# A gated delta rule's triangular inverse in packed 64x64 blocks, and a recurrence that turns U and the state

**Trace summary.** How to read it: one execution, slowest core, us unless ns; L and a number is a source line. 1 busy time by engine, 2 the same in 40 slices (tenths; PEclk the granted TensorE clock), 3 DMA queues, 4 the chain that set the end, 5 groups by cost and what they waited for, 6 DMA issues and landing times. The chain is left out here.

```text
span 749.0 us, 14994 instructions
## 1 busy us (share of the span) xinstructions
PE 639.1 (85%) x4452; PEld 538.4 (72%) x4452; DVE 433.1 (58%) x1553; ACT 326.2 (44%) x847; POOL 190.0 (25%) x259
## 2 busy tenths in 40 slices
PE   3948999998939938999999999999999319999990
PEld 2536999895529935777777777777777319999990
DVE  6588333256505645876767676767676614656563
ACT  1643345113623414565555555555555005444440
POOL 0065972110534630000202020202020222434341
PEclk9978999999969977999999999999999759999995
DMA  7089000944026634000000000000000038585835
GB/s 230 22 154 208 6 0 0 186 69 141 29 89 192 196 111 105 1 1 1 16 0 14 0 14 0 14 0 14 0 14 0 15 100 251 168 281 165 289 116 169
DMA packets 67298, 63.35 MB, mean 85 GB/s; under 512 B 18284, under 2 KB 49009, under 8 KB 66992
## 3 DMA queue, kind: packets, MB, share of 16 engines
q1 hardware_dynamic: 63728, 56.39, 28.9%
q0 software_dynamic: 3520, 6.35, 2.5%
HBM read 43.75 MB, written 19.89 MB: 85 GB/s over the span
## 5 line engine op out<-in xcount | busy, mean ns | idle before, releaser
L1452 PEld LDWEIGHTS bank<-wide,t_PT 128*128 128x128 f32 x1024 | 131.7, 192 | 55.0 <-issue 47.5
L1452 PE MATMUL bank<-wide,t_PT 128*128 128x128 f32 x1024 | 136.8, 277 | 3.5 <-DVE X L1683 2.9
L1414 PE MATMUL bank<-wide,t_xq 128*128 128x512 f32 x260 | 135.1, 602 | 0.8 <-POOL t_xq L1379 0.8
L1525 ACT ACTIVATE t_PT<-bank 128x512 f32<-128x512 f32 x128 | 76.4, 597 | 126.8 <-PE bank L1467 126.8
L1544 DVE TENSOR_REDUCE t_nmx<-bank 128x1 f32<-128x512 f32 x130 | 89.5, 689 | 55.9 <-PE bank L1414 51.0
L1499 ACT ACTIVATE t_Pr<-bank,t_nmx 128x512 f32<-128x512 f32 x129 | 88.0, 682 | 4.5 <-DVE t_nmx L1544 4.5
L1268 POOL DMA_INDIRECT byrow<-e_y,e_dst x62 | 60.5, 976 | 91.5 <-DVE e_y L1236 75.4
L1221 DVE SCALAR_TENSOR_TENSOR e_hT<-bank,c,e_hg 128x128 f32<-128x128 f32 x156 | 43.9, 344 | 61.7 <-ACT e_hg L1192 60.0
L1467 PE MATMUL bank<-C,t_Pr 128*128 128x128 f32 x512 | 77.4, 274 | 0.3 <-ACT t_Pr L1499 0.3
L1129 PE MATMUL bank<-e_xT,e_W 128*128 128x128 f32 x496 | 70.7, 282 | 1.2 <-DMA e_W<-in_w1a 1.2
L1391 POOL DMA_INDIRECT slots<-t_rows,plan_i x28 | 27.0, 964 | 169.4 <-DVE plan_i L1671 163.0
(11 more groups left out here) (272 smaller groups left out, 988.2 us busy)
## 6 DMA issues: line engine op xcount, KB each, us to landing
slots<-fill SPq DMA_DIRECT2D x10, 1040.0 KB, 16.0
e_WG<-in_wgb SPq DMA_DIRECT2D x39, 256.0 KB, 3.2
e_W<-in_w1b SPq DMA_DIRECT2D x39, 256.0 KB, 4.0
e_W<-in_w1a SPq DMA_DIRECT2D x23, 256.0 KB, 3.4
e_xs<-slots SPq DMA_DIRECT2D x62, 65.0 KB, 3.0
w2a<-in_w2a SPq DMA_DIRECT2D x1, 2048.0 KB, 7.6
u<-in_w2b SPq DMA_DIRECT2D x1, 2048.0 KB, 9.7
e_back<-byrow SPq DMA_DIRECT2D x4, 512.0 KB, 6.6
```

Of the source, the lines that this page charges most:

```text
L1414: pe.matmul(BS[u % 4][:, :], xq[u // HEADS][:, :], Kq[:, hd, :], start=True, stop=True).then_inc(s_s, 1)
L1452: last = pe.matmul(BO[:, 0:D], PT[u % 2][:, t * P:(t + 1) * P], VW[:, u % HEADS, t, :], start=(t == 0), stop=(t == KT_N - 1))
L1525: act.activation(PT[u % 2][:, :], BT[u % 2][:, :], ACT.Copy).then_inc(s_pt, 1)
```

**Old kernel.**

| | us |
|---|---|
| median of 3 runs | 752.32 (751.63 to 754.21) |
| profiled execution | 750.84 |
| its span in the trace | 749.0 |
| TensorE busy in the span | 639.1 (85%) |
| VectorE, ScalarE, GpSimd busy | 433.1, 326.2, 190.0 |

**Computes.**

```python
def step(S, inp):
    q_t, k_t, v_t, a_t, b_t, g_t = inp
    Sk = jnp.einsum('bij,bj->bi', S, k_t)
    a = a_t[:, :, None]
    b = b_t[:, :, None]
    S_new = a * (S - b * (Sk[:, :, None] * k_t[:, None, :])) + b * (v_t[:, :, None] * k_t[:, None, :])
    o = jnp.einsum('bi,bij->bj', q_t, S_new) * g_t
    return (S_new, o)
```

**Patch.**

- The inverse up to level 5 consists of two 64x64 diagonal blocks a tile. They are kept packed, `TB` and `RB` of 128 x 64 a tile: partitions 0 to 63 hold the upper block and 64 to 127 the lower. Each product becomes two of 64x64 with 64 moving columns, one on the array's first quarter and one on its last, into the two partition halves of the same bank columns. Evictions and subtractions are 128 x 256 a group instead of 128 x 512.
- Blocks are turned by an ordinary product with an identity as the moving operand, instead of a transpose.
- The last level (6) forms only the upper right corner of `RI`: one 64x64 product from partitions 0 to 63 into 64 to 127, and one back. `RI` is then put together from `RB`, the negated corner and zeros. GpSimd no longer masks for it.
- `bgK` moves from GpSimd to VectorE, one group in each of levels 1 to 4; `EK` goes behind GpSimd's last mask.
- In the recurrence `UT` is a transpose of `U` and `S` one of `ST`. `U` of chunk g+1 is issued before the output of chunk g, the product `ZT` of chunk 0 is left out, and `S` has two buffers.

```diff
-                        dve.tensor_tensor(grp(RI, g), mid_col(ident, 4), t_a[:, :, :], ALU.subtract).then_inc(d_r0, 1)
+                        for h in HALVES:
+                            last = dve.tensor_tensor(grp(RB, g)[h, :, :], mid_col(C[h, IDENT, h], 4), t_a[h, :, h], ALU.subtract)
+                        last.then_inc(d_r0, 1)
...
-                            dve.tensor_tensor(grp(TI, g), grp(TI, g), quad(bank[4 + g][:, :]), ALU.subtract).then_inc(d_t, 1)
+                            dve.tensor_tensor(grp(TB, g), grp(TB, g), quad(bank[4 + g][:, 0:4 * H]), ALU.subtract).then_inc(d_t, 1)
+                        if lv <= CHUNKS:
...
+                            dve.tensor_tensor(grp(bgK, g), kv(g, 0), col(bd, g), ALU.mult)
+                    dve.memset(RI[H:P, :, 0:H], 0.0)
+                    dve.wait_ge(a_r, last_lv * 4)
+                    for g in range(CHUNKS):
+                        dve.tensor_copy(grp(RI, g)[0:H, :, 0:H], grp(RB, g)[0:H, :, :])
+                    for g in range(CHUNKS):
+
+                        dve.wait_ge(q_y, last_lv * 4 + g + 1 - 4)
+                        dve.tensor_scalar(grp(RI, g)[0:H, :, H:P], quad(bank[4 + g][0:H, 0:4 * H]), -1.0, None, ALU.mult)
...
-                    for lv in range(1, LEVELS):
+                    for lv in range(1, last_lv):
...
-                        if lv <= CHUNKS:
-
-                            g = lv - 1
-                            pool.wait_ge(d_kn, CHUNKS + 1)
-                            pool.tensor_tensor(grp(EK, g), kv(g, 0), last_col(dec[:, 1, 4 * g:4 * g + 4], P), ALU.mult)
-                            pool.tensor_tensor(grp(bgK, g), kv(g, 0), col(bd, g), ALU.mult)
+                    for g in range(CHUNKS):
+                        pool.tensor_tensor(grp(EK, g), kv(g, 0), last_col(dec[:, 1, 4 * g:4 * g + 4], P), ALU.mult)
...
+                    def blocks(dst, lhsT, rhs):
+
+                        for b in range(SEQS):
+                            for h in HALVES:
+                                last = pe.matmul(dst[h, b * H:(b + 1) * H], lhsT(b, h), rhs(b, h), start=True, stop=True)
+                        return last
+
+                    def turned(dst, src, g):
+
+                        return blocks(dst, lambda b, h: src[h, 4 * g + b, :], lambda b, h: C[h, IDENT, h])
...
-                    with pe.Fori(1, LEVELS) as lv:
+                    for lv in range(1, last_lv):
...
+                            blocks(bank[g], lambda b, h: AM[h, 4 * g + b, h], lambda b, h: TB[h, 4 * g + b, :]).then_inc(q_x, 1)
...
+                            blocks(bank[4 + g], lambda b, h: RB[h, 4 * g + b, :], lambda b, h: XL[h, 4 * g + b, 0:H]).then_inc(q_y, 1)
...
+                            turned(bank[g], TB, g).then_inc(q_r, 1)
+
+                    lo, hi = HALVES
...
+                            last = pe.matmul(bank[g][hi, b * H:(b + 1) * H], AT[lo, m, hi], TB[lo, m, :], start=True, stop=True)
+                        last.then_inc(q_x, 1)
...
+                            last = pe.matmul(bank[4 + g][lo, b * H:(b + 1) * H], XL[hi, m, 0:H], RB[hi, m, :], start=True, stop=True)
+                        last.then_inc(q_y, 1)
...
-                        mm4(bank[2], [(kvb(g, 1), at(RI, g))] + old_t).then_inc(c_ut, 1)
-                        if g < CHUNKS - 1:
-                            pe.wait_ge(c_ue, g + 1)
-                            mm4(bank[6], [(at(EK, g), at(U, g))]).then_inc(c_st, 1)
-                            mm4(bank[7], [(at(U, g), at(EK, g))]).then_inc(c_s, 1)
+                        turn4(bank[2], at(U, g)).then_inc(c_ut, 1)
...
                         pe.wait_ge(c_ute, g + 1)
-                        if g:
-                            pe.wait_ge(c_me, g)
                         mm4(bank[3], [(at(UT, g), at(QT, g))]).then_inc(c_m, 1)
                         if g < CHUNKS - 1:
-                            zt(g + 1)
-                        if g:
-                            project(g - 1)
+                            pe.wait_ge(c_ste, g + 1)
+                            if g:
+                                pe.wait_ge(c_se, g)
+                            turn4(bank[7], state).then_inc(c_s, 1)
+                            update(g + 1)
+                        if g < CHUNKS - 2:
+                            zt(g + 2)
                         pe.wait_ge(c_me, g + 1)
```

More of the change, by code:

```diff
@@ L38 @@
 LEVELS = 7
+H = P // 2
+HALVES = (slice(0, H), slice(H, P))
 ROW = 130
@@ L499, in build @@
             TI = s2("TI", [P, TILES, P])
+            TB = s2("TB", [P, TILES, H])
+            RB = s2("RB", [P, TILES, H])
             RI = s2("RI", [P, TILES, P])
@@ L502, in build @@
             kb, gQ, rla = TI, XL, AM
+            last_lv = LEVELS - 1
             d_kn = sem("b_kn")
@@ L565, in _ @@
                         dve.wait_ge(d_c, g + 1)
-                        dve.tensor_tensor(grp(RI, g), mid_col(ident, 4), t_a[:, :, :], ALU.subtract).then_inc(d_r0, 1)
+                        for h in HALVES:
+                            last = dve.tensor_tensor(grp(RB, g)[h, :, :], mid_col(C[h, IDENT, h], 4), t_a[h, :, h], ALU.subtract)
+                        last.then_inc(d_r0, 1)
                     chain.run(dve, dve.tensor_tensor(X[:, :, :], X[:, :, :], mid_col(bo_b[:, :], TILES), ALU.add))
-                    with dve.Fori(1, LEVELS) as lv:
+                    for lv in range(1, last_lv):
                         for g in range(CHUNKS):
-                            dve.wait_ge(q_y, lv * 4 + (g + 1 - 4))
-                            dve.tensor_tensor(grp(TI, g), grp(TI, g), quad(bank[4 + g][:, :]), ALU.subtract).then_inc(d_t, 1)
+                            dve.wait_ge(q_y, lv * 4 + g + 1 - 4)
+                            dve.tensor_tensor(grp(TB, g), grp(TB, g), quad(bank[4 + g][:, 0:4 * H]), ALU.subtract).then_inc(d_t, 1)
+                        if lv <= CHUNKS:
+                            g = lv - 1
+                            dve.wait_ge(d_kn, CHUNKS + 1)
+                            dve.tensor_tensor(grp(bgK, g), kv(g, 0), col(bd, g), ALU.mult)
[6 more added lines that the diff above has]
+                        dve.tensor_scalar(grp(RI, g)[0:H, :, H:P], quad(bank[4 + g][0:H, 0:4 * H]), -1.0, None, ALU.mult)
                 @block.gpsimd
@@ L631, in _ @@
                             pe.wait_ge(a_t0, g - 1)
-                        for b in range(SEQS):
-                            last = pe.transpose(bank[7 - g % 2 * 2][:, b * P:(b + 1) * P], RI[:, 4 * g + b, :], ident)
-                        last.then_inc(q_t0, 1)
+                        turned(bank[7 - g % 2 * 2], RB, g).then_inc(q_t0, 1)
                     pe.wait_ge(a_t0, CHUNKS)
@@ L637, in _ @@
                     pe.wait_ge(d_ev, 2 * CHUNKS)
-                    with pe.Fori(1, LEVELS) as lv:
+                    for lv in range(1, last_lv):
                         for g in range(CHUNKS):
[L641 to L646, removed]
-                        for g in range(CHUNKS):
[L648 to L652, removed]
-                        for g in range(CHUNKS):
[L654 to L657, removed]
@@ new lines, in _ @@
+                            pe.wait_ge(a_r, lv * 4 + g + 1 - 4)
+                            pe.wait_ge(p_am, lv * 4 + g + 1 - 4)
+                            blocks(bank[g], lambda b, h: AM[h, 4 * g + b, h], lambda b, h: TB[h, 4 * g + b, :]).then_inc(q_x, 1)
+                        for g in range(CHUNKS):
+                            pe.wait_ge(a_x, lv * 4 + g + 1 - 4)
+                            blocks(bank[4 + g], lambda b, h: RB[h, 4 * g + b, :], lambda b, h: XL[h, 4 * g + b, 0:H]).then_inc(q_y, 1)
@@ new lines, in _ @@
+                        for g in range(CHUNKS):
+                            pe.wait_ge(d_t, lv * 4 + g + 1 - 4)
+                            turned(bank[g], TB, g).then_inc(q_r, 1)
+                    lo, hi = HALVES
+                    for g in range(CHUNKS):
+                        pe.wait_ge(a_r, last_lv * 4 + g + 1 - 4)
+                        for b in range(SEQS):
+                            m = 4 * g + b
+                            last = pe.matmul(bank[g][hi, b * H:(b + 1) * H], AT[lo, m, hi], TB[lo, m, :], start=True, stop=True)
+                        last.then_inc(q_x, 1)
@@ L659, in _ @@
+                    for g in range(CHUNKS):
+                        pe.wait_ge(a_x, last_lv * 4 + g + 1 - 4)
+                        for b in range(SEQS):
+                            m = 4 * g + b
+                            last = pe.matmul(bank[4 + g][lo, b * H:(b + 1) * H], XL[hi, m, 0:H], RB[hi, m, :], start=True, stop=True)
+                        last.then_inc(q_y, 1)
                 @block.scalar
@@ L674, in _ @@
                         act.wait_ge(q_t0, g + 1)
-                        act.activation(grp(TI, g), quad(bank[7 - g % 2 * 2][:, :]), ACT.Copy).then_inc(a_t0, 1)
-                    with act.Fori(1, LEVELS) as lv:
```

(79 more changed lines are left out.)

**Estimate beforehand.** The prediction took TensorE as the bound where the change acts, with GpSimd's masks second; savings of 13.5 (five levels), 5.5 (last level) and 6.5 (recurrence) sum to 25.5 us, giving about 727 us, range 714 to 745.

**Outcome.** The kernel now needs 4.0% less time.

The changed kernel takes 722.07 us (720.12 to 724.36) against 751.98 us for the kernel before, measured beside it: ratio 0.9599, 95% interval 0.9571 to 0.9628, so 29.9 us less.

The account below looks back on a forecast made before the run.

Parts of the forecast that it names:

- A level was put at 6.2 us: Each of the inversion's five levels with three sweeps: from 8.89 us to 6.2 us, saving 2.7 us a level.
- ideal halving: In a level: first two sweeps cost half, 1.8 us each, the turning sweep stays near 1.8, giving 5.4 us.
- imperfect pairs: In a level: products on the two quarters hardly overlap perfectly; with one multiplication moved to VectorE, 6.2 instead of 5.4 us.
- Five steady levels: Inversion's five levels with three sweeps: saving 5 x 2.7 = 13.5 us in all.
- The last level: End of the inversion: two quarter-size sweeps stay, the third and its copies go; 9 us to about 3.5, saving 5.5.
- The recurrence was put at 6.5 us less: Recurrence: ten products go and seven turns come, 5.8 us less; first product and negation go, 1.8; about 1 returns.
- come back as waits: Recurrence: about 1 us of the saving returns as waits for evictions.
- On the path: All 25.5 us shorten the kernel: TensorE is without gaps there and the routing waits for the recurrence.
- The way to the other side: Quarters do not overlap: level 10.7 us, nine more over five; with lower TensorE clock about 757 us; slower had chance 0.07.
- won elsewhere: Savings outside the five levels, taken as 11.5 us, mostly eaten if the quarters do not overlap.

**Why the prediction was right, and which terms were off.**

The kernel went from 751.98 to 722.07 us; 727 was forecast, in a range of 714 to 745. The direction, the engine and the mechanism were right. Two terms of the sum were too small: the level's for its size, and the recurrence's because it left out a stretch of low clock in the kernel before.

**Main cause: the two quarters of the array work at the same time.** An inverse kept as two 64x64 blocks a tile needs twice as many products. A record of such a product costs its quarter 57.5 ns where one of 128x128 costs 112 (3.57 us for 32), so half the time and twice the number would nearly cancel, and the gain is that two run at a time. A sweep of a level over all tiles went from 3.57 us (32 records of 128x128) to 1.87 us (64 records of 64x64), and the turning sweep from 1.75 to 1.87. A level fell from 8.89 to 5.60 us on an engine that had no gaps. That it is the overlap was shown by adding work. When one product on the first quarter was repeated for every pair, the sweep went to 3.68 us; when one on each quarter was repeated, it went to 3.73, practically the same. A record costs its own quarter 57.5 ns, and nothing to the other. Whether the rows, the columns or the partitions of operands and results have to differ for this was not separated. With only the order changed, so that four products of one quarter came before the four of the other, a sweep took 2.30 us and the kernel 729.56. The Trainium skill, TensorEngine Tiling (Array Packing), section Key Properties, says that "Tiles operate independently: Different tiles can execute LdWeights and Matmul in parallel"; these sweeps agree. The Trainium skill says on the same page, in Gotcha 1: PSUM Pressure, that different row tiles cannot access the same PSUM bank at the same time. Here the two quarters lie on different rows and write to the two partition halves of one bank, and still overlap: 1.87 us for 64 records, where one quarter alone needed 1.69 for 32 in the last level. The measurement decides for the time: if the writes do take turns, it costs nothing here.

**A level was put at 6.2 us and measured 5.60.** The forecast started from 5.4 us for ideal halving and added a loss for imperfect pairs and for a multiplication that moves to VectorE. The loss was mis-sized. The pairs overlap almost perfectly (two records in 58.4 ns against 57.5 for one quarter's record), and the moved multiplication fits into VectorE's idle time. Five steady levels would save 5 x 3.29 = 16.5 us, where 13.5 was forecast. The traces have 17.2: 46.2 us before (76.20 to 122.37) and 29.0 after (77.91 to 106.89). Half a us of the rest is the first sweep of level 1, which ran in part at a low clock in both kernels and lost 1.7 us by it before and 1.2 after.

**The last level was right.** It was to save 5.5 us; with the step to the recurrence it went from 10.2 to 4.5 us, 5.6 less.

**The recurrence was put at 6.5 us less and gave 7.7, and part of that is clock.** Its stretch fell from 41.1 to 33.4 us; with the new recurrence alone the kernel was 8.5 us faster (742.33 against 750.84). Ten products of four sequences went, seven turns came, and the product and negation ahead of the first U went: 5.8 + 1.8 = 7.6 us. About 1 us was to come back as waits, and it did. TensorE's waits before products, behind the first U, are 0.69, 0.34, 0.85 and 0.78 us after, and 0.69 and 0.78 before: 1.2 us more. That the total still came out larger is due to something the sum left out. The kernel before ran the start of its recurrence at half the clock (timeline, then a window of the same trace, where 0.50, the third figure from the end, is the granted clock):

```profile
135.71 1.92 PE L719 MATMUL bank<-RI,wide 128*128 128x128 f32 x8
137.42 1.50 PE L719 MATMUL bank<-AM,EK 128*128 128x128 f32 x8
138.76 1.06 PE L719 MATMUL bank<-EK,AM 128*128 128x128 f32 x8
139.65 1.06 PE L719 MATMUL bank<-QT,XL 128*128 128x128 f32 x8
```

```profile
135.00:138.00 3.00, 3.00 (x16) 3.00 (x15) 0.69 (x1) 0.34 (x1) 0.00 (x0) 0.50 1.20 220
```

Three sweeps take 4.41 us there, from the first U's start at 134.35 to 138.76, where the next ones take 0.89 each: 1.7 us lost. TensorE had stood idle for 1.10 and 0.69 us ahead of them, with one sweep between. With the old recurrence behind the new inversion the clock was 0.50 from 111 to 117 us too, and the stretch took 42.3 us. In all five traces with the new recurrence it reads 1.00 over the whole stretch, and four of them have 33.4 us and one 33.8. Without the clock the new recurrence saves about 6.0 us, an estimate (7.7 less 1.7), close to the 6.5 of the forecast. Why the clock stays up was not isolated.

**On the path: confirmed.** Without gaps TensorE is in the levels only; in the old recurrence it was busy for 37.8 of 41.1 us. The new inversion alone gave 20.9 us (729.93), the new recurrence alone 8.5, and both 29.9. What stands behind the recurrence kept its length within scatter, 574.4 to 577.0 us in the five traces compared.

**Not foreseen: a later start.** The first product of level 1 stands at 77.9 us after and 76.2 before, and two other traces with the new inversion have 76.7 and 76.5. The preparation of `RB` is now two subtractions of 64 partitions instead of one of 128, so eight of 0.99 us in the mean against four of 0.93, and TensorE waits for it: 3.92 us for the last `RB` where it waited 1.94 for the last `RI`. How much of the later start it makes was not isolated, as the same old code gave 76.2 and 74.8 us in two traces.

**The way to the other side did not come.** It needed quarters that wait for each other, which would have made a level 10.7 us, and a lower clock under the small products. The 3.68 us for 64 records on one quarter bear out the price of the first, but the quarters do not wait. (Its sum takes 11.5 us as won elsewhere, where the forecast's own terms, 5.5 and 6.5, make 12.0.) The granted clock reads 1.00 from 81 to 107 us, the stretch of the small products. It was 0.50, the level of 1.2 GHz, from 74 to 80 us, after TensorE had begun to stand idle for 3.92 us, and the first sweep of level 1 took 3.07 us for that. The kernel before had such a stretch too, 0.50 from 77 to 80 us, and its first sweep took 5.28 us instead of 3.57: the small products did not bring it.

**What to carry to other kernels.**

A block-diagonal operand that is packed by partition halves can double TensorE's rate, if the two halves go to different rows and columns of the array and alternate in program order. Quarters that share rows or columns were not tried. Estimate such a sweep by the records on the busier quarter, not by the sum. Before halving TensorE's time, look at the engine that comes next: here GpSimd's masks fill 5.4 of the new 5.6 us, so a further cut on TensorE alone would bring about 0.2 us a level, an estimate from these two. Before a saving is put down to the work that went, compare the granted clock of the stretch in both traces: 1.7 of the recurrence's 7.7 us were clock. If both a matrix and its transpose are made by products, a transpose of one is half the records.

**What the runs showed of the hardware.**

- Two quarters on the diagonal overlap fully on float32 products with 64 moving columns: 64 records in 1.87 us, and 128 in 3.73. One quarter needs 57.5 ns a record.
- In the two traces with the old recurrence the granted clock fell to 0.50 for 3 to 7 us at its start, behind idle stretches of TensorE of 1.10 or 0.76 us and 0.69 us. In the five traces with the new one it stayed at 1.00.
- Products on the first quarter start ahead of older ones on the last quarter. With the products of a quarter grouped by four, records of two sweeps alternate at the turn (88.32, 88.37, 88.42, 88.43 us in that trace), and about three overlap at each. The Trainium skill, TensorE: Matmul & The Clock Gate, Part 3, calls matmuls strictly in program order in start and end, "no reordering". The start times of this trace do not agree with that for different quarters, as far as its records are exact to some tens of ns.
- Halving the width of an eviction does not halve it: ScalarE took 384 ns for 128x256 and about 600 for 128x512, and VectorE's subtraction 421 against 688.
